# Mode mixing of a Fourier layer over two cycles: block 0 one cycle sooner in PSUM bank 1, block 1 behind the second inverse, copies behind the first turn

**Trace summary.** One profiled execution on the slowest core, in us unless ns is written; L12 is line 12 of the kernel. 1 busy time (PEld: TensorE's weight loads), 2 busy tenths in 40 slices (PEclk: granted clock), 3 DMA queues, 4 the chain that ended last, 5 costly groups with the idle time before them and its releaser, 6 DMA issues. The chain is left out here.

```text
span 5596.9 us, 197095 instructions
## 1 busy us (share of the span) xinstructions
PE 4437.2 (79%) x92266; PEld 2064.1 (37%) x92266; DVE 3013.5 (54%) x2938; ACT 3200.4 (57%) x2536; POOL 576.2 (10%) x164
## 2 busy tenths in 40 slices
PE   6678687888888878888888788888878888856776
PEld 2334343322344443222444443222444433214555
DVE  6767766223666664225667663226666752235545
ACT  4445455777555556776555557775555567742322
POOL 1111111001111111001111110001111110000000
PEclk8778787998788888997888888997888889976655
DMA  2333323100233332001332332002233321002100
GB/s 47 106 118 108 107 81 104 54 9 13 80 88 109 83 99 77 23 5 23 109 89 81 109 89 62 11 7 71 84 91 108 82 73 42 3 15 85 30 26 15
DMA packets 372350, 366.17 MB, mean 65 GB/s; under 512 B 248942, under 2 KB 307694, under 8 KB 370158
## 3 DMA queue, kind: packets, MB, share of 16 engines
q1 hardware_dynamic: 371566, 353.94, 22.0%
HBM read 246.89 MB, written 106.95 MB: 63 GB/s over the span
## 5 line engine op out<-in xcount | busy, mean ns | idle before, releaser
L826 POOL TENSOR_TENSOR xsq<-h 128x2048 f32<-128x2048 f32 x160 | 576.0, 3600 | 4311.7 <-ACT h L838 4311.7
L838 ACT ACTIVATE h<-ps,cb 128x2048 f32<-128x2048 f32 x320 | 631.0, 1972 | 595.1 <-PE ps L457 541.3
L701 DVE TENSOR_TENSOR h<-ps,h 128x1024 f32<-128x1024 f32 x640 | 738.7, 1217 | 186.0 <-PE ps L477 186.0
L733 DVE STREAM_TRANSPOSE hturn<-h 128x2048 f32<-128x2048 f32 x256 | 590.5, 2307 | 373.5 <-issue 246.2
L850 ACT ACTIVATE h<-h,bet,gam 128x2048 f32<-128x2048 f32 x320 | 670.7, 2096 | 204.7 <-DVE h L701 204.7
L518 PE MATMUL ps<-hturn,dft_y 32*32 32x256 f32 x16384 | 626.9, 605 | 117.4 <-DVE hturn L733 100.7
L457 PEld LDWEIGHTS ps<-idft_y,zturn 28*64 28x64 f32 x32768 | 541.8, 193 | 382.7 <-issue 381.7
L457 PE MATMUL ps<-idft_y,zturn 28*64 28x64 f32 x32768 | 591.8, 293 | 75.8 <-issue 75.0
L592 PE MATMUL ps<-xsq,f 128*64 128x512 f32 x2048 | 506.9, 616 | 85.5 <-ACT hturn L889 55.8
L879 ACT ACTIVATE xsq<-ps,b 128x1024 f32<-128x1024 f32 x512 | 541.9, 1109 | 47.0 <-PE ps L580 46.5
L844 ACT ACTIVATE xsq<-h 128x2048 f32<-128x2048 f32 x160 | 306.9, 1918 | 352.9 <-PE ps L561 352.7
(11 more groups left out here) (152 smaller groups left out, 4153.6 us busy)
## 6 DMA issues: line engine op xcount, KB each, us to landing
mix_w<-scr_w SPq DMA_DIRECT2D x336, 384.0 KB, 4.8
scr_x<-xs SPq DMA_DIRECT2D x128, 288.0 KB, 3.6
xm<-scr_x SPq DMA_DIRECT2D x512, 72.0 KB, 2.2
scr_y<-ym SPq DMA_DIRECT2D x96, 384.0 KB, 6.3
yx<-scr_y SPq DMA_DIRECT2D x512, 72.0 KB
mix_w<-in_l_mix SPq DMA_DIRECT2D x48, 384.0 KB, 5.5
scr_w<-mix_w SPq DMA_DIRECT2D x48, 384.0 KB, 2.6
scr_p<-pos_s SPq DMA_DIRECT2D x8, 1024.0 KB, 3.9
```

The lines of the kernel that those rows point to most:

```text
L701: v.tensor_tensor(hv, ps[:, 4 + 2 * (j % 2):6 + 2 * (j % 2), :], hv, ALU.mult).then_inc(z_done, 1)
L733: v.transpose(ht[:].rearrange("p a b c -> p (a b c)"), h[b][:, g, 2 * ip:2 * ip + 2].rearrange("p a w n -> p (a w n)")).then_inc(ht_done, 1)
L826: nc.gpsimd.tensor_tensor(sq, hv, hv, ALU.mult).then_inc(sq_half, 1)
L838: s.activation(h[b][:, g, :, w, :], ps[:, 0:4, :], ACT.Identity, bias=cb[:, k:k + 1]).then_inc(y_cp, 1)
```

**Starting point.**

| | before |
|---|---|
| median of 3 runs | 5590.04 us |
| profiled execution, its own time | 5598.64 us |
| its span in the trace | 5596.9 us |
| TensorE matmul busy | 4437.2 us (79%) |
| TensorE weight load busy | 2064.1 us (37%) |
| VectorE busy | 3013.5 us (54%) |
| ScalarE busy | 3200.4 us (57%) |
| GpSimd busy | 576.2 us (10%) |
| mean granted TensorE clock | 0.819 |
| HBM read / written | 246.89 MB / 106.95 MB |

**Task.**

```python
h = layer_norm(x @ fc0_w + fc0_b, ln0_g, ln0_b)
for i in range(4):
    x_ft = rfft2(h)                                   # 64 x 33 modes
    out_ft[:, :, :12, :12]  = einsum('bixy,ioxy->boxy', x_ft[:, :, :12, :12],  w1)   # mode mixing
    out_ft[:, :, -12:, :12] = einsum('bixy,ioxy->boxy', x_ft[:, :, -12:, :12], w2)
    h = layer_norm(irfft2(out_ft) + conv_w[i] @ h + conv_b[i], ln_g[i], ln_b[i])     # gelu for i < 3
h = gelu(gelu(h @ fc1_w + fc1_b) @ fc2_w + fc2_b) @ fc3_w + fc3_b                    # the head
...                                                   # attention, feed-forward
```

**Change tried.** Block 0 of a mixing runs in the cycle before, in bank 1, in the places that block 2 has in the mixing cycle. Block 1 stays in banks 4 and 5 behind the second half of the inverse transform. The weight loads and the stores follow the blocks. On VectorE the copy of block 1 stands behind the first turn of the forward transform; on ScalarE the copy of block 0 stands behind the estimate of the cycle before. The waits are set to match.

```diff
--- before.py
+++ after.py
@@ -271,7 +271,7 @@
 
     def mix_bank(t, half):
 
-        return 4 + half if t < 2 else 1
+        return 4 + half if t == 1 else 1
 
     def mixed(t, half):
 
@@ -352,6 +352,15 @@
                     sp.dma_start(yx[64 * i:64 * i + KROWS, ii % 2, ip].rearrange("p k c -> p (k c)"),
                                  scr_y[m % 2].rearrange("(n b) r t k -> b n (r t) k", b=BI)[n]
                                  ).then_inc(yx_in[ii % 2], 16)
+
+        def mixing_step(m, t):
+            if fresh(m):
+                for i in range(4 * t, 4 * t + 4):
+                    store_piece(m, i)
+            for i in range(PIECES * m + 4 * t + SLOTS, PIECES * m + 4 * t + SLOTS + 4):
+                if i < 8 * (CYCLES // 40) * PIECES:
+                    load_piece(i)
+            mixed_out(m, t)
 
         consts = [(dft_y, "k_dft_y"), (dft_x, "k_dft_x"), (idft_x, "k_idft_x"), (idft_y, "k_idft_y"),
                   (ones_w, "k_ones_w"), (minus, "k_minus"), (sign, "k_sign"), (flip, "k_flip"), (f1, "l_fc1"),
@@ -387,16 +396,13 @@
                 spectrum(u - 3, 0)
             if u < CYCLES and 5 <= n < 37 and n % 4 == 1:
                 spectrum(u - 5, 1)
+            m = mixing(u + 1)
+            if m is not None:
+                mixing_step(m, 0)
             m = mixing(u)
             if m is not None:
-                for t in range(3):
-                    if fresh(m):
-                        for i in range(4 * t, 4 * t + 4):
-                            store_piece(m, i)
-                    for i in range(4):
-                        if PIECES * m + 4 * t + 4 + i < 8 * (CYCLES // 40) * PIECES:
-                            load_piece(PIECES * m + 4 * t + 4 + i)
-                    mixed_out(m, t)
+                mixing_step(m, 1)
+                mixing_step(m, 2)
                 load_mixed(u + 2)
             if u >= 2 and stage(u - 2)[0] == LAYERS or u == CYCLES:
                 out_tokens = [u - 2, u - 1] if u == CYCLES else [u - 2]
@@ -428,7 +434,7 @@
                 need(pe, zt_done, 2 * inverses(u + 1))
                 need(pe, m2_done, NSTEP * heads(u - 1) - 1 if u else 0)
                 need(pe, m3_cp, 2 * heads(u - 1) - 1 if u else 0)
-                need(pe, mix_a, 3 * mixes(u))
+                need(pe, mix_a, 3 * mixes(u) + (mixing(u) is not None))
             else:
                 need(pe, y_cp, 2 * u + 1)
             if k == 0 and w == 0:
@@ -482,14 +488,12 @@
             if t == 0 and half == 0:
                 need(pe, xm_in[0], 8 * 16 * (m + 1))
                 need(pe, xm_in[1], 8 * 16 * (m + 1))
-            if t == 0:
+            if t == 1:
                 need(pe, z_done, 4 * (u - 1) + 3)
-            elif t == 1:
-                need(pe, mix_v if half == 0 else mix_a, 3 * m + 1)
             elif half == 0:
                 need(pe, y_cp, 2 * u + 2)
             else:
-                need(pe, mix_v, 3 * m + 3)
+                need(pe, mix_v, 3 * m + t + 1)
             for part in range(2):
                 i = 4 * t + 2 * half + part
                 if fresh(m):
@@ -618,7 +622,7 @@
             now, last = u < CYCLES, u >= 1
             turning = last and stage(u - 1)[0] < LAYERS
             following = u + 1 < CYCLES and stage(u + 1)[0] > 0
-            m = mixing(u)
+            m, first = mixing(u), mixing(u + 1)
             if now:
                 pointwise(u, 0)
                 if stage(u)[0]:
@@ -628,9 +632,6 @@
             if last:
                 for j in range(4):
                     spread(u - 1, j)
-            if m is not None:
-                mix(u, m, 0, 0)
-                mix(u, m, 0, 1)
             if now:
                 pointwise(u, 1)
                 if stage(u)[0]:
@@ -650,13 +651,17 @@
                 forward_y(u - 1, 1)
             elif last:
                 hidden(u - 1, 1)
-            if m is not None:
+            if first is not None:
+                mix(u, first, 0, 0)
+            elif m is not None:
                 mix(u, m, 2, 0)
             if now:
                 variance(u, 1)
             if following:
                 inverse_x(u + 1, 1)
-            if m is not None:
+            if first is not None:
+                mix(u, first, 0, 1)
+            elif m is not None:
                 mix(u, m, 2, 1)
             if turning:
                 forward_x(u - 1)
@@ -785,27 +790,32 @@
                 token_end(u - 2)
             turning = last and stage(u - 1)[0] < LAYERS
             following = u + 1 < CYCLES and stage(u + 1)[0] > 0
-            m = mixing(u)
+            m, first = mixing(u), mixing(u + 1)
             if last:
                 for j in range(4):
                     scale(u - 1, j)
-            if m is not None:
-                for t in range(2):
-                    if fresh(m):
-                        for i in range(4):
-                            centred(m, 4 * t + i)
-                    mix_copy(m, t)
+            if m is not None and fresh(m):
+                for i in range(4):
+                    centred(m, 4 + i)
             if turning:
                 turn_h(u - 1, 0)
+            if m is not None:
+                mix_copy(m, 1)
+            if turning:
                 turn_h(u - 1, 1)
             if following:
                 turn_z(u + 1, 0)
+            if first is not None and fresh(first):
+                for i in range(4):
+                    centred(first, i)
             if turning:
                 turn_x(u - 1)
-            if m is not None:
-                if fresh(m):
-                    for i in range(4):
-                        centred(m, 8 + i)
+            if m is not None and fresh(m):
+                for i in range(4):
+                    centred(m, 8 + i)
+            if first is not None:
+                mix_copy(first, 0)
+            elif m is not None:
                 mix_copy(m, 2)
             if following:
                 turn_z(u + 1, 1)
@@ -897,14 +907,12 @@
         for u in range(CYCLES + 1):
             now, last = u < CYCLES, u >= 1
             turning = last and stage(u - 1)[0] < LAYERS
-            m = mixing(u)
+            m, first = mixing(u), mixing(u + 1)
             if now:
                 copy_out(u, 0)
             if last:
                 final(u - 1, 0)
                 final(u - 1, 1)
-            if m is not None:
-                mix_copy(m, 0)
             if now:
                 copy_out(u, 1)
             if m is not None:
```

**Outcome.** Faster: a run takes 2.6% less time than it did.

The changed kernel takes 5445.44 us in the median of four runs (5436.8 to 5448.84); the kernel before, run beside it, 5590.47 us. The ratio is 0.974, with a 95% interval of 0.9723 to 0.9757: 145 us less. The profiled execution took 5448.84 us, its span is 5447.1 us, and its mean granted TensorE clock 0.831 (0.819 before).

The account below looks back on a forecast made before the run. A chain through TensorE, VectorE and ScalarE in turn was taken to bound each cycle. Saving 5.7 us less 2.1 us, net 3.6 us in 32 mixing cycles, gave 115 us; less new waits and clock, 5490 us, range 5445 to 5560.

Parts of the forecast that it names:

- the front shrinks from 13.7 to 8.0 us, which saves 5.7 us: Mixing cycle, squares to first transform over y: without block 0, only block 1 and 0.67 us of wait remain, saving 5.7 us.
- the cycle before pays the two halves, 2.1 us: Cycle ahead of the mixing: block 0 at its end, on the chain to the statistics, costs its two halves, 2.1 us.
- 32 mixings at 3.6 us: All 32 mixing cycles: net saving of 3.6 us in each, 115 us.
- the centring: First batch, four mixings centring weights: most of TensorE's 86.1 us of wait only moves; nothing counted for it.
- some of the gain goes to new waits and a lower granted clock: New waits at the end of the cycle before and a lower granted clock take some gain, leaving 5490 us.
- The way to the other side: Cycle before pays 6.2 us, as VectorE's long turn and weight transfers delay it: about 5606 us; slower by over 0.2%: 0.08.
- the rival for the cause: VectorE's copy and turn order mainly causes the gain; restoring the order would give a ratio of 0.987 or more; no chance given.

**Why the prediction held, and which term was mis-sized.**

The forecast was 5490 us with a range of 5445 to 5560, and faster with a chance of 0.87; measured were 5445.44 us, a ratio of 0.974 (0.9723 to 0.9757), inside the range by 0.4 us, where the changed kernel's own runs lie 12 us apart: that it fell inside is luck. The direction held, and the mechanism in the main; the size did not: 100 us were forecast, 145 us came.

**The main cause.** Block 0 of the mixing, and the load of block 1's weights that waits for block 0's slots, stood ahead of the first transform over y, on the path that sets the length of a mixing cycle. Both have left it, and the cycle shrank with its front. The front, the stretch from the start of GpSimd's squares to that transform, fell from 15.6 to 8.7 us in the mean of the 24 mixing cycles without centring and without the head, and the cycles from 35.5 to 28.6 us; behind the front they are as long as before (19.8 and 19.9 us). Of these 6.9 us, TensorE's mixing matmuls account for 3.2 us: block 0 is gone from there, where it ran at a granted clock of 0.50 (2.80 us in one cycle; now two halves of 1.06 us at 1.00 in the cycle ahead). Pauses in which TensorE waited for nothing that the profile shows account for 2.3 us, the wait for the scaling ahead of block 0 for 0.8 us, and other waits for the rest.

How the gain is split between the block and the load depends on what is changed first, so neither is shown to be the larger. With the changed kernel's loads alone put back to about where they were, it takes 5523 us, a ratio of 0.9883 (0.9862 to 0.9903): the block and the copies alone bring 1.2 of the 2.6 points, the earlier load the other 1.4. With nearly all bytes of the weights that are not centred left out of both kernels, the change still brings 1.7 points, and 0.9 go with the bytes. The two overlap: block 0 in front covered most of the load that it delayed. With two thirds of block 0 left out of the kernel before, the wait for weights in the mean front grew from 0.13 to 0.85 us, and with block 0 gone and the load late it is 2.0 us. Block 0 is also cheaper at its new place: two thirds of it left out are worth 1.5% at the old place and 0.4% at the new one, where the cut does not come clear of the noise, as a part of it runs in time in which TensorE would wait for VectorE.

**The step "the front shrinks from 13.7 to 8.0 us, which saves 5.7 us".** This is the term that was mis-sized, and two errors in it partly cancelled. It read one cycle, and that cycle had a short front: the mean of the 24 is 15.6 us before and 8.7 us after, 6.9 us saved. In the very cycle that was read, 13.7 became 9.1 us, 4.6 us saved and less than forecast, as the two halves of block 1 took 2.5 us and not 2.1 and a pause of 0.57 us stood between them. The step named waits for copies and weights in the front and put the pauses at nothing. Measured are 0.13 us of waits for weights in the mean front, and 2.6 us of pauses with no releaser, up to 4.69 us each, of which 0.3 us is left.

**The step "the cycle before pays the two halves, 2.1 us".** Measured are 2.5 us in the mean of 24 (534.2 to 594.6 us in all). The matmuls are 2.1 us as priced; 0.9 us of pauses is new (0.2 to 1.1 us), half 1 waits 0.3 us for the copy of half 0, and a wait of 0.7 us for VectorE's second turn, which block 0 now fills, is gone.

**The step "32 mixings at 3.6 us".** The 24 plain ones gave 4.4 us each (6.9 less 2.5), 105 us. The four beside the head, which the prediction did not set apart, gave 6.8 us each; why they gave more is not shown. The four with centred weights gave 3.6 us each: 14.8 us less in the mixing cycle and 11.2 us more in the one ahead, so the centring mostly moved, as the prediction had it.

**The step "some of the gain goes to new waits and a lower granted clock".** It took 15 us off. The new waits came, but they cost 0.4 us in each of 24 cycles, about 10 us, over the block's own run. The lower clock did not come: the mean granted clock rose from 0.819 to 0.831, and TensorE's matmul time fell from 4437.2 to 4383.3 us for the same instructions.

**The way to the other side**, a cycle before that pays 6.2 us because the copy of half 0 stands behind the long turn and weights disturb two cycles, was there in kind: half 1 waits 0.3 us for that copy and pauses of 0.9 us are new there. It was there at 2.5 us and not at 6.2. The order of copy and turn on VectorE, the rival for the cause, is worth at most a few tenths of a per cent: with the copy put back ahead of the turn the kernel took 5450.56 us, a ratio of 0.9762 (0.9739 to 0.9786), not clearly apart from the changed kernel's.

**The pauses with no releaser** are waits for instructions, as far as the traces show it: those over 0.3 us all stand at one place modulo 256 of TensorE's instruction stream, and 172 of the 179 in the two kernels end 1.2 to 1.6 us behind the landing of a packet of 256 instructions. With the bytes of the weights that are not centred cut and nothing else changed, all idle time of this kind in the kernel before fell from 138.6 to 67.8 us.

**What stays open.** On which step of the fetch the weight transfers act, since the fetch itself was not varied, and how the gain is to be split between the block and the load beyond the two bounds above.

**What to carry to other kernels.**

When a block of work is taken off a chain, look at what its end releases, and move that too: here, with the weight loads left late, the move of the block brought 1.2 points instead of 2.6. Price such a term from the mean of all its cycles and not from one: here the waits that the move removed were those that varied most. Here the block cost least where TensorE was already at its high clock and already waited for another engine.

**What the runs showed of the hardware.**

Matmuls on four column groups cost no more time than on one: 24 of 32 by 64 took 2.76 us where 96 took 2.80 us, so leaving groups out is no way to shorten a block; leaving modes out cut it to 1.10 us. TensorE can stand for up to 4.7 us at a fixed place of the program with nothing to wait for by the profile; one such pause was 3.71 us with full weight loads beside it, 1.70 us with small ones and 0.80 us with the loads moved away. Such pauses stand 256 of TensorE's instructions apart, or a multiple of that, and end about 1.4 us behind the landing of a packet of 16,384 bytes of instructions. And the same 96 matmuls cost 2.80 us at a granted clock of 0.50 and 2.1 us at 1.00, so where a block stands is also a choice of its clock.
